# Batch 6's residual kept in PSUM, its normalisation moved to ScalarE, and the last batch's x3 and adapter cut in token halves

**Profile.** The page is one execution under the profiler, slowest core; times in us unless marked ns, Lnnn a source line. Parts: engine busy times, 40 slices in busy tenths (PEclk is TensorE's granted clock), DMA queues, the critical chain, the costliest instruction groups (busy, mean ns, idle before and its releaser), DMA issues.

```text
span 82.0 us, 1618 instructions
## 1 busy us (share of the span) xinstructions
PE 73.5 (90%) x384; PEld 58.4 (71%) x384; DVE 56.3 (69%) x266; ACT 43.1 (53%) x133; POOL 45.1 (55%) x98
## 2 busy tenths in 40 slices
PE   4999999997999999999999999997999965999800
PEld 4998877774858896888697879774888752767400
DVE  0100535959387879787977896799996999269980
ACT  0000065436826791979097829767986992942000
POOL 6520418643100368597769627966985548697220
PEclk9999999999999999999999999999999999999997
DMA  0788999995897999995000300030030000301412
GB/s 0 246 266 211 327 335 395 404 386 117 291 334 183 351 395 403 394 353 197 0 0 8 128 0 0 7 121 4 0 128 0 0 0 8 128 0 64 172 57 90
DMA packets 7098, 13.34 MB, mean 163 GB/s; under 512 B 802, under 2 KB 1058, under 8 KB 7090
## 3 DMA queue, kind: packets, MB, share of 16 engines
q1 hardware_dynamic: 5776, 10.73, 37.5%
q10 hardware_dynamic: 1314, 2.52, 9.3%
HBM read 11.13 MB, written 2.11 MB: 161 GB/s over the span
## 4 chain that ended last, share of the span: by engine, by line
PE 65%; DVE 19%; ACT 9%; issue 3%; POOL 0%; DVEq 0%; ACTq 0%; POOLq 0%
PE ps_v L314 17%; PE ps_l L303 13%; PE ps_p L355 7%; PE ps_y L405 6%; PE ps_y L400 5%; PE ps_sd L365 5%; PE ps_y L376 4%; DVE x_fm L521 3%; DVE centred L556 2%; PE ps_y L303 2%; ACT prob L692 2%; PE ps_t L344 2%; PE ps_t L341 2%; DVE stats L532 2%; ACT own L708 2%
## 5 line engine op out<-in xcount | busy, mean ns | idle before, releaser
L314 PE MATMUL ps_v<-wt_sb,x_fm 128*128 128x320 f32 x64 | 19.5, 435 | 0.3 <-ACT v_tm L681 0.3
L850 POOL TENSOR_TENSOR x3c<-x_tm,gc_sb 128x256 f32<-128x256 f32 x14 | 9.9, 729 | 7.5 <-DMA gc_sb<-table_dram 6.1
L314 PEld LDWEIGHTS ps_v<-wt_sb,x_fm 128*128 128x128 f32 x64 | 11.2, 190 | 3.7 <-POOL wt_sb L838 0.5
L863 POOL TENSOR_TENSOR scaled<-n_tm,gc_sb 128x256 f32<-128x256 f32 x12 | 8.5, 731 | 7.2 <-ACT n_tm L722 7.2
L521 DVE SCALAR_TENSOR_TENSOR x_fm<-ps_t,ps_p,own 128x128 f32<-128x128 f32 x32 | 9.2, 349 | 3.6 <-ACT own L708 3.6
L303 PE MATMUL ps_l<-x_fm,w_sb 128*128 128x256 f32 x48 | 11.4, 381 | 0.0
L365 PE MATMUL ps_sd<-x_fm,wt_sb 128*128 128x257 f32 x32 | 9.1, 406 | 1.0 <-DVE x_fm L521 0.9
L303 PEld LDWEIGHTS ps_l<-x_fm,w_sb 128*128 128x128 f32 x48 | 9.0, 190 | 1.3
L838 POOL TENSOR_TENSOR wt_sb<-wt_sb,ident 128x256 f32<-128x256 f32 x8 | 6.0, 748 | 6.6 <-DMA wt_sb<-w_dram 6.5
L355 PE MATMUL ps_p<-prob_t,v_tm 128*128 128x129 f32 x64 | 9.0, 284 | 0.0
L871 POOL TENSOR_TENSOR out_tm<-scaled,x3c 128x256 f32<-128x256 f32 x12 | 8.5, 728 | 0.0
(11 more groups left out here) (85 smaller groups left out, 135.7 us busy)
## 6 DMA issues: line engine op xcount, KB each, us to landing
wt_sb<-w_dram SPq DMA_DIRECT2D x8, 257.5 KB, 6.4
w_sb<-w_dram SPq DMA_DIRECT2D x8, 257.0 KB, 5.0
gc_sb<-table_dram SPq DMA_DIRECT2D x8, 256.0 KB, 7.1
wt_sb<-w_dram SPq DMA_DIRECT2D x5, 321.0 KB, 5.0
out_dram<-out_tm SPq DMA_DIRECT2D x6, 256.0 KB, 2.0
x_fm<-xT_dram ACTq DMA_DIRECT2D x4, 256.0 KB, 5.1
wt_sb<-w_dram ACTq DMA_DIRECT2D x3, 321.0 KB, 5.6
x_fm<-xT_dram SPq DMA_DIRECT2D x3, 256.0 KB, 5.0
```

What stands on the lines that cost most here:

```text
L314: mm = nc.tensor.matmul(ps_v[:, s * 512:s * 512 + V_COLS], x1_fm[b][:, k, s * P:(s + 1) * P], wt_sb[b][:, k * V_COLS:(k + 1) * V_COLS], st ...
L850: nc.gpsimd.tensor_tensor(x3c[b][:, s, :], x3_tm[b][:, s, :], gc_sb[b][:, DIM:2 * DIM], ALU.add).then_inc(x3c_ready, 1)
L863: nc.gpsimd.tensor_tensor(scaled[b][:, s, :], n_tm[b][:, s, :], gc_sb[b][:, 0:DIM], ALU.mult).then_inc(scaled_ready, 1)
```

**Old kernel.**

| | before |
|---|---|
| median of 3 runs | 83.90 us (83.88 to 84.01) |
| profiled execution | 83.76 us, span 82.0 us |
| TensorE busy | 73.5 us, 90% |
| VectorE / ScalarE / GpSimd busy | 56.3 / 43.1 / 45.1 us |
| granted TensorE clock, mean | 0.993 |

**Reference program.**

```python
for 8 batches, x is 256 tokens x 256 features, all float32; each batch picks its own weights by index
x = x + (x @ W0 + b0)                                  # first layer
s = tanh(x @ W1 + b1) . v                              # one score per token
p = softmax over masked s (prefix, postfix or cloze mask by batch)
x = x + (p @ x) / count(mask)                          # attention pooling
x = x + (x @ W2.T + b2)                                # second layer; its result is x3
z = relu(x3 @ Wd + bd);  y = x3 + z @ Wu + bu          # adapter
out = x3 + layernorm(y) * g + b
```

**Patch.** Four things are changed. The residual of batch 6 is built by TensorE in `ps_y`, as that of batch 7 was in `ps_l0`; y of batch 6 goes to `ps_l0` and the residual of batch 7 to `ps_p[0]`. Batch 6 is normalised by ScalarE (`y_normalise`), and VectorE multiplies and adds in two passes over both token blocks. Batch 7 runs from x3 on by token halves (x3, down, relu, up), with its down bias column computed by itself. In VectorE's order row denominators, probabilities, `y_shift` and the statistics of batch 6 change places, and `nbmax_o` becomes one operation for both blocks in all batches.

```diff
--- before.py
+++ after.py
@@ -129,11 +129,15 @@
         v_blocks = ps_v[:, :].rearrange("p (s n) -> p s n", s=TB)
         att = v_blocks[:, :, V_COLS:V_COLS + ATT]
 
+
         scores = [ps_l0[:, 0:SEQ] if b == LAST else ps_sd[:, 0:SEQ] for b in range(BATCHES)]
-        y_blocks = [[(ps_v if b == LAST else ps_y)[:, s * n:s * n + DIM] for s in range(TB)]
+        y_bank = [ps_v if b == LAST else ps_l0 if b == LAST - 1 else ps_y for b in range(BATCHES)]
+        y_blocks = [[y_bank[b][:, s * n:s * n + DIM] for s in range(TB)]
                     for b, n in ((b, 512 if b == LAST else DIM) for b in range(BATCHES))]
-        residual_last = ps_l0
+        residuals = {LAST - 1: ps_y, LAST: ps_p[0]}
         down = ps_sd[:, 0:SEQ + 1]
+
+        last_down = [ps_sd[:, 0:P], ps_t[:, 0:P]]
         pooled = [x[:, 0:TB * (P + 1)].rearrange("p (j n) -> p j n", j=TB) for x in ps_p]
 
         c = TB * (P + 1)
@@ -169,7 +173,9 @@
         down_done = sem("down_done")
         x3t_done = sem("x3t_done")
         up_done = sem("up_done")
-        last_residual_done = sem("last_residual_done")
+        residual_done = sem("residual_done")
+        last_down_done = sem("last_down_done")
+        last_z_ready = sem("last_z_ready")
 
         x1_ready = sem("x1_ready")
         pre_ready = sem("pre_ready")
@@ -369,6 +375,8 @@
             def x3_to_tm(b):
                 if b == LAST:
                     pe.wait_ge(vtm_ready, all_of(b))
+                elif b == LAST - 1:
+                    pe.wait_ge(nmask_ready, all_of(LAST, TB))
                 elif b > 0:
                     pe.wait_ge(ntm_ready, all_of(b - 1, TB))
                 for k in range(CH):
@@ -378,23 +386,55 @@
                 if b < LAST:
                     mm.then_inc(x3t_done, 1)
 
-            def last_residual_to_tm():
-                pe.wait_ge(nmask_ready, all_of(LAST, TB))
+            def last_down_bias():
+                pe.wait_ge(w3_in[LAST], 16)
+                pe.wait_ge(shift_ready, all_of(LAST, 2))
+                pe.wait_ge(z_ready, all_of(LAST - 1))
+                for k in range(CH):
+                    mm = nc.tensor.matmul(ps_sd[:, SEQ:SEQ + 1], wt_sb[LAST][:, WD + k * BOT:WD + (k + 1) * BOT], x3_fm[LAST][:, k, SEQ:SEQ + 1],
+                                          start=(k == 0), stop=(k == CH - 1))
+                mm.then_inc(down_done, 1)
+
+            def last_down_half(s):
+                pe.wait_ge(x3fm_ready, TB * CH * LAST + CH * (s + 1))
+                if s == 0:
+                    pe.wait_ge(zbias_ready, all_of(LAST))
+                for k in range(CH):
+                    mm = nc.tensor.matmul(last_down[s], wt_sb[LAST][:, WD + k * BOT:WD + (k + 1) * BOT], x3_fm[LAST][:, k, s * P:(s + 1) * P],
+                                          start=(k == 0), stop=(k == CH - 1))
+                mm.then_inc(last_down_done, 1)
+
+            def last_x3_to_tm(s):
+                pe.wait_ge(vtm_ready, all_of(LAST))
+                for k in range(CH):
+                    nc.tensor.matmul(y_blocks[LAST][s][:, k * P:(k + 1) * P], x3_fm[LAST][:, k, s * P:(s + 1) * P],
+                                     ident[:, :], is_transpose=True, start=(k == 0), stop=False, skip_group_check=True)
+
+            def last_up(s):
+                pe.wait_ge(last_z_ready, s + 1)
+                nc.tensor.matmul(y_blocks[LAST][s], z_fm[LAST][:, s * P:(s + 1) * P], wt_sb[LAST][:, WU:WU + DIM],
+                                 start=False, stop=True, skip_group_check=True).then_inc(up_done, 1)
+
+            def residual_to_tm(b):
+                if b == LAST:
+                    pe.wait_ge(x3fm_ready, all_of(b, TB * CH))
+                else:
+                    pe.wait_ge(ntm_ready, all_of(b - 1, TB))
                 for k in range(CH):
                     for s in range(TB):
-                        nc.tensor.matmul(residual_last[:, s * DIM + k * P:s * DIM + (k + 1) * P], x3_fm[LAST][:, k, s * P:(s + 1) * P],
+                        nc.tensor.matmul(residuals[b][:, s * DIM + k * P:s * DIM + (k + 1) * P], x3_fm[b][:, k, s * P:(s + 1) * P],
                                          ident[:, :], is_transpose=True, start=(k == 0 and s == 0), stop=False, skip_group_check=True)
 
-            def last_residual_bias():
-                pe.wait_ge(gc_in[LAST], 16)
+            def residual_bias(b):
+                pe.wait_ge(gc_in[b], 16)
                 for s in range(TB):
-                    mm = nc.tensor.matmul(residual_last[:, s * DIM:(s + 1) * DIM], ones[0:1, :], gc_sb[LAST][0:1, DIM:2 * DIM],
+                    mm = nc.tensor.matmul(residuals[b][:, s * DIM:(s + 1) * DIM], ones[0:1, :], gc_sb[b][0:1, DIM:2 * DIM],
                                           start=False, stop=True, skip_group_check=True)
-                mm.then_inc(last_residual_done, 1)
+                mm.then_inc(residual_done, 1)
 
             def adapter_up(b):
                 pe.wait_ge(z_ready, all_of(b))
-                if b < LAST:
+                if b < LAST - 1:
                     pe.wait_ge(x3tm_ready, all_of(b))
                 for s in range(TB):
                     nc.tensor.matmul(y_blocks[b][s], z_fm[b][:, s * P:(s + 1) * P], wt_sb[b][:, WU:WU + DIM],
@@ -444,15 +484,21 @@
             key_sum_rows(LAST)
             pool(LAST - 1)
             adapter_down(LAST - 1)
+            x3_to_tm(LAST - 1)
             transpose_probs(LAST)
-            x3_to_tm(LAST - 1)
+            adapter_up(LAST - 1)
+            last_down_bias()
             pool(LAST)
-            adapter_up(LAST - 1)
-            adapter_down(LAST)
-            x3_to_tm(LAST)
-            last_residual_to_tm()
-            adapter_up(LAST)
-            last_residual_bias()
+            residual_to_tm(LAST - 1)
+            residual_bias(LAST - 1)
+            last_down_half(0)
+            last_x3_to_tm(0)
+            last_down_half(1)
+            last_x3_to_tm(1)
+            last_up(0)
+            last_up(1)
+            residual_to_tm(LAST)
+            residual_bias(LAST)
 
         @block.vector
         def _(dve):
@@ -479,12 +525,10 @@
                 nc.vector.tensor_reduce(nbmax[b][:, :], scores[b].rearrange("p (b l) -> p b l", b=TB), AX.X, ALU.min).then_inc(nbmax_ready, 1)
                 dve.wait_ge(nbmax_ready, all_of(b))
 
-                for j in range(TB):
-                    nc.vector.tensor_scalar(nbmax_o[b][:, j:j + 1], nbmax[b][:, j:j + 1], mask_b[b][:, FLAG + j:FLAG + j + 1], None,
-                                            ALU.add).then_inc(nbmax_o_ready, 1)
+                nc.vector.tensor_tensor(nbmax_o[b][:, :], nbmax[b][:, :], mask_b[b][:, FLAG:FLAG + TB], ALU.add).then_inc(nbmax_o_ready, 1)
 
             def row_maxima(b):
-                dve.wait_ge(nbmax_o_ready, all_of(b, TB))
+                dve.wait_ge(nbmax_o_ready, all_of(b))
                 for j in range(TB):
                     nc.vector.tensor_tensor_reduce(nmasked[b][:, j, :], scores[b][:, j * P:(j + 1) * P], mask_b[b][:, 0:P],
                                                    1.0, nbmax_o[b][:, 1 - j:2 - j], ALU.add, ALU.min, nmax[b][:, j:j + 1]).then_inc(nmask_ready, 1)
@@ -509,8 +553,8 @@
                 dve.wait_ge(rdenom_ready, all_of(b))
                 nc.vector.tensor_tensor(wother_n[b][:, :], rdenom, wother[b][:, :], ALU.mult).then_inc(wothern_ready, 1)
 
-            def normalise_probs(b):
-                for j in range(TB):
+            def normalise_probs(b, blocks=range(TB)):
+                for j in blocks:
                     nc.vector.scalar_tensor_tensor(prob_n[b][:, j, :], prob[b][:, j, :], rdenom[:, j:j + 1], ident_ps,
                                                    ALU.mult, ALU.add).then_inc(probn_ready, 1)
 
@@ -522,6 +566,14 @@
                                                        pooled[m][:, 1 - j, P:P + 1], own[b][:, m, j * P:(j + 1) * P],
                                                        ALU.mult, ALU.add).then_inc(x3fm_ready, 1)
 
+            def last_x3():
+                dve.wait_ge(own_ready, all_of(LAST, CH))
+                for j in range(TB):
+                    for m in range(CH):
+                        nc.vector.scalar_tensor_tensor(x3_fm[LAST][:, m, j * P:(j + 1) * P], weight_rows[:, j * P:(j + 1) * P],
+                                                       pooled[m][:, 1 - j, P:P + 1], own[LAST][:, m, j * P:(j + 1) * P],
+                                                       ALU.mult, ALU.add).then_inc(x3fm_ready, 1)
+
             def bottleneck_bias(b):
                 dve.wait_ge(down_done, all_of(b))
                 nc.vector.tensor_tensor(zbias[b][:, :], wt_sb[b][:, BD:BD + 1], down[:, SEQ:SEQ + 1], ALU.subtract).then_inc(zbias_ready, 1)
@@ -559,13 +611,23 @@
             def vector_out(b, s):
                 dve.wait_ge(centred_ready, TB * (b - LAST + 1) + s + 1)
                 dve.wait_ge(rstd_ready, all_of(b) + (s if b == LAST else 0))
-                if b == LAST:
```

(55 more changed lines are left out.)

**Forecast.** Bound by a chain from TensorE's pooling of batch 7 through ScalarE's own rows into VectorE until the last store. Last statistics 0.9 to 1.0 us later, less perhaps 0.2 given back, sum +0.7: 84.6 us, range 83.6 to 85.3.

**Outcome.** Run time went up by 0.69%.

| | before | after |
|---|---|---|
| median of 5 runs | 84.01 us (83.88 to 84.20) | 84.75 us (84.61 to 85.17) |
| ratio after / before | | 1.0069, 95% interval 1.0043 to 1.0096 |
| profiled execution | 83.76 us, span 82.0 us | 85.17 us, span 83.4 us |
| VectorE / ScalarE / GpSimd busy | 56.3 / 43.1 / 45.1 us | 57.8 / 43.0 / 43.5 us |

A forecast was written before the change was run, and what follows sets the result against it.

The forecast's parts named there:

- the chain through VectorE in the last ten microseconds: Tail: TensorE's pooling of batch 7, ScalarE's own rows, then VectorE to the last store; last statistics start 0.9 to 1.0 later.
- VectorE would wait for ScalarE's normalising of batch 6: Tail, after the shift of batch 6: VectorE waits for ScalarE's two normalising passes, 1.02 us.
- the two wide passes cost 0.7 each: Tail, after the normalising: two wide VectorE passes, an estimated 0.7 us each, from 0.43 for half the width.
- x3 by token halves waits for the second own rows: Batch 7: x3 by token halves needs both own rows, another 0.4 us, half of 0.86.
- pooling of batch 7 would start 0.7 later: TensorE: batch 6's adapter, 1.03 us, and single-column matmuls, about 0.35, go ahead, partly filling waits; 0.7 later than 71.11.
- 0.2 given back by earlier row denominators: Tail: row denominators no longer wait behind the 0.67 us shift, which gives back perhaps 0.2 us.
- One small VectorE operation per batch: All batches: one small VectorE operation removed in each; given no gain, since TensorE is busy nearly all the time there.
- The way to 83.6 us that the prediction named: Tail: TensorE's idle stretches near 70 swallow the moved matmuls, wide passes cost 0.5 each; 83.6 us, chance of faster 0.24.
- The rival that the merged addition is slow by itself: With flags in PSUM, nbmax_o would stay at 0.5 to 0.75 us, kernel 84.8 us or more; no chance given.
- The rival that the whole loss lies in the tail: Whole 0.74 us arises in the tail; with two small operations back, still 84.6 to 84.8 us; no chance given.
- what I expected: Merged addition alone in the kernel before: held up by GpSimd, it loses 0.3 to 0.5 us, 84.3 to 84.5.

**Why the time came out as predicted, and why the sum behind it did not.**

The main cause of the 0.74 us (84.01 to 84.75 us) is two separate costs. The first lies in the tail, the time from the down matmul of batch 6 to the end, which grew from 14.06 to 14.44 us: with the normalising of batch 6 on ScalarE, VectorE stands idle for 1.14 us between x3 of batch 7 and the two wide passes of batch 6. With VectorE finishing batch 6 itself again the tail was 13.84; the wait is worth 0.60 us, and the rest of the change gives some 0.2 of it back. The second is the small addition that writes `nbmax_o`, ahead of the row maxima. Merged into one operation with both operands in SBUF it is held up by GpSimd and lengthens the 44.44 us between the down matmuls of batch 0 and batch 6 by 0.36. With `nbmax_o` written by two one-column operations again that stretch is 44.44 and the kernel took 84.43 beside a before of 84.11; with batch 6 also finished by VectorE the tail is 13.82 and the kernel took 83.91 beside a before of 84.28.

That 0.38 and 0.36 sum to the 0.74 of the medians is partly luck, since the first two batches count as well. There the merged addition gained 0.35 us in two kernels, where it took 0.16 us in both batches, and lost 0.13 in the profiled execution of the changed kernel. The 0.36 is thus the price in the middle of the kernel, and not what the merging costs in every execution.

The prediction said 84.6 us, 0.7 above, and 84.75 was measured. Its steps:

- That the chain through VectorE in the last ten microseconds sets the end, and that the start of the last statistics tells it: right for the tail. They start 0.38 us later, counted from the down matmul of batch 6, and that stage is 0.38 longer.
- That VectorE would wait for ScalarE's normalising of batch 6, 1.02 us, and that the two wide passes cost 0.7 each: right, 1.14 us of waiting with the 1.02 in it, and 0.69 each. From the end of x3 of batch 7 to the last statistics it took 2.60 us (2.6 to 2.7 was forecast), and 2.81 before. With VectorE's own centring put back the last statistics came 0.81 us earlier and the tail was 0.60 shorter.
- That x3 by token halves waits for the second own rows, 0.4 more: right, 0.36.
- That pooling of batch 7 would start 0.7 later, with 0.2 given back by earlier row denominators: mis-sized, most of all the 0.2. Pooling started 0.23 later, all told. The probabilities were ready 0.38 earlier, since the denominators no longer stood behind a shift that took 0.67; and of the 1.53 us of matmuls put in front (1.03 and 0.50) 0.61 came through. The 0.67 was a wait for GpSimd: the shift ended at 69.36, when GpSimd's output sum did (69.35), and writing it by columns in the kernel before brought the last statistics 0.36 earlier. With the own rows, x3 started 0.59 later, where the sum had 0.9 (1.1, less the 0.2). This is why the tail lost 0.38 and not the 0.7 of the sum.
- "One small VectorE operation per batch (TensorE is busy nearly all the time there, so I give that nothing)": this step failed. The operation was not removed but exchanged for one that reads two SBUF tiles, and it took 0.53 to 0.74 us in seven of eight batches instead of 0.33. TensorE's busy share hid that in three of the six batches between the down matmuls of batch 0 and 6, and not in the other three, which lost 0.15, 0.10 and 0.09 us: the row maxima gate the down matmul (its wait on `nmask_ready`) and the exponentials. It was 0.36 lost where nothing was foreseen, and it made up for the 0.3 too much in the tail. The right total came from two errors of opposite sign.

The way to 83.6 us that the prediction named did not come about: pooling did start later, and the wide passes took 0.69 and not 0.5.

The rival that the merged addition is slow by itself fell: with its flags read from PSUM it took 0.156 us in all eight batches, beside the same GpSimd work. The rival that the whole loss lies in the tail fell with the 44.80 against 44.44 us in the stretch ahead of it, which was 44.44 to 44.46 in every kernel without the merged addition or with one of its operands in PSUM, and 44.80 to 44.82 in every one with both in SBUF.

What stays open: in the kernel before, the merged addition alone made it faster (83.92 us, ratio 0.995, interval 0.992 to 0.998), against what I expected. The trace shows the same 0.38 lost in the middle, 0.35 gained over the first two batches, where GpSimd happened to be idle, and 0.42 gained in the tail, where the shift now fell between two GpSimd operations; the last was seen in one trace and is not tested apart. In the changed kernel the tail gain is not to be had again, as the shift stands elsewhere and took 0.16. Whether the first two batches gain or lose (9.48 or 9.96 us from the first score rows to the first down matmul were seen with the same code in them) hangs on when GpSimd's work there, released by loads, falls; how often it does which was not measured.

**What to carry to other kernels.**

Count SBUF operands before merging two small VectorE operations: here one operation on two SBUF tiles took 0.53 to 0.74 us beside GpSimd's work, and two that take the second operand as a per-partition scalar 0.33. With one of the two operands in PSUM it took 0.156. Look in the tile view for a least and a most duration that differ (0.16 and 0.74 here): what lies above the least can be a wait that no idle time shows. And when work is moved ahead of a critical step, price it against the idle time it falls into, not only by its own duration.

**What the runs showed of the hardware.**

An addition of two columns, 0.16 us alone, took up to 0.74 us when a GpSimd operation on SBUF tiles (0.70 us) had begun just before it; it ended within 0.05 us of GpSimd's. A one-source operation was held up too: the `veps` operation of two columns took 0.17 us for each of batches 0 to 6 in before and once 0.41 in after, and 0.41 to 0.42 at the same place in the four other kernels that keep batch 6's new order. At 74.56 in before it began 0.12 us ahead of GpSimd's end and took its usual 0.17. The row of the 0.41, with GpSimd's beside it:

```profile
72.25 1.42 POOL L932 TENSOR_TENSOR scaled<-n_tm,gc_sb 128x256 f32<-128x256 f32 x2 [1.79 <-ACT n_tm L790]
...
73.28 0.41 DVE L593 TENSOR_SCALAR veps<-meanvar 128x2 f32<-128x2 f32 x1
```

It ended at 73.69 with GpSimd's scale, at 73.67, whereas the one-column `tensor_scalar` operations of `nbmax_o` in before stayed within 0.202 to 0.215 us in all 16 instances, 14 of them beside a GpSimd operation. The Trainium skill, SBUF — State Buffer, section "Who interferes with whom", says that `tensor_scalar` can enter a mode that uses both read ports and then contends as well; the 0.41 us agrees with that for two columns, though the trace does not show the mode, and none of the one-column instances was held up.
